# Moving elementwise work of a fused decoder layer from VectorE to ScalarE and GpSimd, with a new order of work on every engine

## The diff under test

- The third layernorm's rows, (x - mean) * rstd, were one VectorE instruction. Now VectorE computes only -mean * rstd for each row (`ln3_shift`), and ScalarE makes the rows as rstd * x + shift.
- All eight row blocks are scaled by their norms on ScalarE; before, ScalarE scaled four and VectorE four.
- The gate's second product (times `up`) and the inner smoothing go from VectorE to GpSimd. The factor 0.5 of the second product is put into the weights' scales once, ahead of the loop.
- The reciprocals of the query sums are taken for two blocks in one instruction, so that GpSimd's normalising waits for the pair.
- The lists of all four engines are in a new order. On TensorE a pass now begins in the middle of what was one, so some work there moves to the next pass by number and stays in its place in time; the two products that feed the gate, the transposes and the down product also stand differently towards each other. GpSimd does both smoothings before the query blocks 2 to 7.

The diff, cut to its core:

```diff
             def normalise(b, s):
-                pool.wait_ge(S["q_inv"], 8 * b + s + 1)
+                pool.wait_ge(S["q_inv"], 4 * b + s // 2 + 1)
...
+            def gated(fb):
+                pool.wait_ge(S["i_order"], 6 * fb + 1)
+                pool.wait_ge(S["up_ready"], fb + 1)
+                nc.gpsimd.tensor_tensor(sig[:, :], sig[:, :], up[:, :], ALU.mult).then_inc(S["gated"], 1)
+
+            def inter_smooth(fb):
+                pool.wait_ge(S["i_order"], 6 * fb + 2)
+                nc.gpsimd.tensor_tensor(xi[:, :], inter[:, :], inv_i[:, :], ALU.mult).then_inc(S["xi_ready"], 1)
...
@@ -1258,23 +1268,23 @@
                 lb, kb, b, fb, hb = i + 2, i + 1, i, i - 1, i - 2
                 if x:
                     normalise(b, 0)
+                    normalise(b, 1)
                 if f:
                     rstd3_pow(fb)
-                if x:
-                    normalise(b, 1)
-                if f:
                     smooth(fb, 0)
+                    smooth(fb, 1)
                 if x:
                     normalise(b, 2)
-                if f:
-                    smooth(fb, 1)
-                if x:
                     normalise(b, 3)
                     normalise(b, 4)
+                    normalise(b, 5)
                     heads_bias(b)
-                    normalise(b, 5)
                     normalise(b, 6)
                     normalise(b, 7)
+                if f:
+                    gated(fb)
+                    inter_smooth(fb)
+                if x:
                     norm_pow(b)
                 if f:
                     output_sum(fb)
...
+            def ln3_rows(fb):
+                act.wait_ge(S["shift3_ready"], fb + 1)
+                if counts(2 * fb):
+                    act.wait_ge(S["xs_ready"], 2 * fb)
+                nc.scalar.activation(xb[:, :], x2[:, :], ACT.Identity, scale=rstd3[:, 0:1],
+                                     bias=shift3[:, 0:1]).then_inc(S["xb_ready"], 1)
...
                 if x:
+                    query_exp(b, 3)
+                    key_out(b, 5)
+                if f:
+                    ln3_rows(fb)
+                if x:
                     key_out(b, 6)
-                    query_exp(b, 3)
+                    query_exp(b, 4)
                     query_out(b, 0)
                 if k:
                     key_exp(kb, 0)
...
-            def ln3_rows(fb):
+            def ln3_shift(fb):
                 dve.wait_ge(S["rstd3_ready"], fb + 1)
-                if counts(2 * fb):
-                    dve.wait_ge(S["xs_ready"], 2 * fb)
-                nc.vector.tensor_scalar(xb[:, :], x2[:, :], mom3[:, 0:1], rstd3[:, 0:1], ALU.subtract,
-                                        ALU.mult).then_inc(S["xb_ready"], 1)
+                if counts(fb):
+                    dve.wait_ge(S["xb_ready"], fb)
+                nc.vector.scalar_tensor_tensor(shift3[:, :], mom3[:, 0:1], -1.0, rstd3[:, :], ALU.mult,
+                                               ALU.mult).then_inc(S["shift3_ready"], 1)
...
-                nc.vector.reciprocal(qinv[:, s % RING, :], qsum[:, s % RING, :]).then_inc(S["q_inv"], 1)
+                nc.vector.reciprocal(qinv[:, s - 1:s + 1, :], qsum[:, s - 1:s + 1, :]).then_inc(S["q_inv"], 1)
...
@@ -1564,37 +1582,28 @@
                 dve.wait_ge(S["sig_ready"], fb + 1)
                 nc.vector.scalar_tensor_tensor(sig[:, :], sig[:, :], 1.0, gate[:, :], ALU.add, ALU.mult).then_inc(S["i_order"], 1)
-            def gated(fb):
-                dve.wait_ge(S["i_order"], 8 * fb + 1)
-                dve.wait_ge(S["up_ready"], fb + 1)
-                nc.vector.scalar_tensor_tensor(sig[:, :], sig[:, :], 0.5, up[:, :], ALU.mult, ALU.mult).then_inc(S["i_order"], 1)
-
             def inter_clip(fb):
-                dve.wait_ge(S["i_order"], 8 * fb + 2)
+                dve.wait_ge(S["gated"], fb + 1)
...
-            def inter_smooth(fb):
-                dve.wait_ge(S["i_order"], 8 * fb + 3)
-                nc.vector.tensor_tensor(xi[:, :], inter[:, :], inv_i[:, :], ALU.mult).then_inc(S["i_order"], 1)
...
-                code_max(xi[:, :], 2, "i_order", 8 * fb + 4)
+                dve.wait_ge(S["xi_ready"], fb + 1)
+                code_max(xi[:, :], 2, "i_order", 6 * fb + 2)
...
+                    silu_twice(fb)
+                if x:
                     query_sum(b, 7)
                     query_inverse(b, 7)
                 if f:
-                    silu_twice(fb)
-                    gated(fb)
+                    up_out(fb)
+                if k:
+                    query_max(kb, 0)
+                if f:
                     inter_clip(fb)
-                    inter_smooth(fb)
+                if k:
+                    query_take(kb, 0)
+                    query_max(kb, 1)
+                if f:
                     inter_max(fb)
-                if k:
-                    query_max(kb, 0)
-                    query_max(kb, 1)
-                if f:
                     inter_scale(fb)
                     inter_inverse(fb)
-                if k:
-                    query_take(kb, 0)
-                    query_take(kb, 1)
-                if f:
                     inter_round(fb)
                     inter_code(fb)
                 if k:
+                    query_take(kb, 1)
+                if f:
+                    code_out(fb)
+                if k:
                     query_sum(kb, 0)
-                if f:
-                    code_out(fb)
+                if x:
+                    squares_take(b)
                 if k:
                     query_max(kb, 2)
-                if x:
-                    squares_take(b)
+                if f:
+                    down_out(fb, 0)
+                    down_out(fb, 1)
+                if k:
+                    query_sum(kb, 1)
+                    query_max(kb, 3)
+                    query_take(kb, 2)
+                    query_take(kb, 3)
+                    query_inverse(kb, 1)
+                if x:
+                    normed_out(b, 0)
+
+            def vectors_ready():
+                dve.wait_ge(S["ffn_vectors"], 16 * 6)
+                nc.vector.tensor_scalar(sw_u[:, :], sw_u[:, :], 0.5, None, ALU.mult).then_inc(S["halved"], 1)
+                dve.wait_ge(S["halved"], 1)
             walk(dve, run, lambda turn: cast_pieces(dve, "dve", nc.vector.tensor_copy, turn),
-                 lambda: dve.wait_ge(S["ffn_vectors"], 16 * 6))
...
             def run(i, l, k, x, f, h):
                 lb, kb, b, fb, hb = i + 2, i + 1, i, i - 1, i - 2
+                if f:
+                    key_context(fb, 4)
+                    query_transpose(fb, 1)
+                    key_context(fb, 5)
+                if x:
+                    key_project(b, 1)
+                    context_transpose(b, 0)
+                if f:
+                    key_context(fb, 6)
+                    key_context(fb, 7)
+                    query_project(fb, 5)
+                    query_transpose(fb, 2)
+                if x:
+                    key_project(b, 2)
+                if f:
+                    query_project(fb, 6)
+                    heads(fb)
+                    query_transpose(fb, 3)
+                    query_project(fb, 7)
+                if h:
+                    code_transpose(hb, 0)
+                if x:
+                    key_project(b, 3)
+                if f:
+                    query_transpose(fb, 4)
+                if x:
+                    context_transpose(b, 1)
+                if h:
+                    feed(ba, hb, 0, wg, "gate_full")
+                    code_transpose(hb, 1)
+                if f:
+                    attended(fb, 0)
+                    query_transpose(fb, 5)
+                if h:
+                    feed(bu, hb, 1, wu, "up_full")
+                if f:
+                    query_transpose(fb, 6)
+                if x:
+                    key_transpose(b, 0)
+                    query_project(b, 0)
+                if f:
+                    query_transpose(fb, 7)
+                if x:
+                    query_project(b, 1)
+                    key_transpose(b, 1)
+                if f:
+                    attended(fb, 1)
+                if h:
+                    inter_transpose(hb)
                 if x:
                     query_project(b, 2)
                 if h:
                     down(hb, 0)
...
```

More of the change, by code:

```diff
@@ L1075, in phase_rest @@
         rstd3 = sb("rstd3", [P, 1])
+        shift3 = sb("shift3", [P, 1])
         xb = sb("xb", [P, E], BF16)
@@ L1106, in phase_rest @@
             q_norm eq_full eq_out fin_full fin_out ss_taken r_ready row_scaled0 row_scaled1 rb_full x2_ready g_bias order3 var3
-            rstd3_ready xb_ready xs_ready f_order scaled rounded codes_ready codet_full codet_out gate_full up_full gate_ready
-            up_ready sig_ready i_order codei_ready codeit_full codeit_out down_full down_taken y_ready k_order kinv_ready
```

(101 more changed lines are left out.)

75 lines of the change are left out of this document (2 added, 73 removed).

## The program it belongs to

```python
def xattn(q, k, v, Wq, Wk, Wv, Wo, bo, g):        # q: b x 128 x 1024, 8 heads of 64
    qh = einsum('bcn,oc->bon', q, Wq).reshape(b, 8, 64, -1)
    kh, vh = ...                                  # from the context, the same way
    qh = softmax(qh, axis=-2) * SCALE             # over the 64 of a head
    kh = softmax(kh, axis=-1)                     # over the 1024 columns
    context = einsum('bhdn,bhen->bhde', kh, vh)
    out = einsum('bhde,bhdn->bhen', context, qh).reshape(b, 512, -1)
    out = einsum('bcn,oc->bon', out, Wo) + bo[None, :, None]
    norm = maximum(sqrt(sum(out * out, axis=1, keepdims=True)), 1e-12)
    return out / norm * g * sqrt(128)

def dynamic_quant(x, inv_smooth):
    xs = x * inv_smooth
    scale = maximum(max(abs(xs), axis=-1, keepdims=True) / 127, 1e-8)
    return clip(round(xs / scale), -127, 127), scale

def ffn(x, ...):                                  # 1024 -> 512 -> 1024
    x = x.astype(bfloat16)
    gate = quant_gemm(*dynamic_quant(x, inv_gate), w_gate, s_wgate)
    up = quant_gemm(*dynamic_quant(x, inv_up), w_up, s_wup)
    inter = clip(silu(gate) * up, -10, 10).astype(bfloat16)
    return quant_gemm(*dynamic_quant(inter, inv_inter), w_down, s_wdown)

x = x + attn(layernorm(x), ...)
x = x + xattn(layernorm(x), ctx, ctx, ...)
x = x + ffn(layernorm(x), ...)                    # layernorm over 1024: the third
```

## Where the time went without the edit

| what | us |
|---|---|
| median of 3 runs | 2678.09 |
| lowest, highest | 2676.61, 2682.95 |
| the profiled execution's own time | 2678.79 |
| its span | 2676.9 |

### Profiler output for the unedited kernel

How to read it: one execution, slowest core, us unless ns; L and a number is a source line. 1 busy time by engine, 2 the same in 40 slices (tenths; PEclk the granted TensorE clock), 3 DMA queues, 4 the chain that set the end, 5 groups by cost and what they waited for, 6 DMA issues and landing times.

```text
span 2676.9 us, 54775 instructions
## 1 busy us (share of the span) xinstructions
PE 2504.6 (94%) x16880; PEld 1513.1 (57%) x16880; DVE 2188.6 (82%) x4294; ACT 1725.0 (64%) x4759; POOL 1097.7 (41%) x907
## 2 busy tenths in 40 slices
PE   0899999999999999995799999999999999999995
PEld 0455555555555555552466666666666666666663
DVE  6877777777777777763599999999999999999995
ACT  2656666655666665553486777767777676777763
POOL 0334444444444444442144443444434444344442
PEclk9999999999999999997899999999999999999997
DMA  5222222222222222211411111111111111111110
GB/s 192 64 86 73 92 73 94 94 94 94 71 93 74 91 94 94 94 66 61 169 40 64 48 47 47 47 63 47 47 47 47 55 47 55 47 47 47 48 55 16
DMA packets 54258, 188.90 MB, mean 71 GB/s; under 512 B 6208, under 2 KB 7616, under 8 KB 54208
## 3 DMA queue, kind: packets, MB, share of 16 engines
q1 hardware_dynamic: 54208, 188.28, 20.4%
HBM read 121.11 MB, written 67.14 MB: 70 GB/s over the span
## 4 chain that ended last, share of the span: by engine, by line
PE 40%; DVE 5%; issue 5%; ACT 1%; POOL 1%; DMA 1%; DVEq 0%; ACTq 0%; POOLq 0%; SPq 0%
PE ba L1823 6%; PE bk L1862 4%; PE bt L1802 4%; PE bt L1813 3%; PE bk L1779 2%; PE bk L1781 2%; PE bk L1780 2%; PE bq L1765 2%; PE ba L1844 2%; PE bu L1844 2%; PE bq L1767 2%; PE bq L1766 2%; PE ba L1850 1%; DVE kneg L1505 1%; PE ba L1878 1%
## 5 line engine op out<-in xcount | busy, mean ns | idle before, releaser
L515 ACT ACTIVATE prob<-prob,negmax 128x128 f32<-128x128 f32 x1024 | 396.1, 389 | 230.4 <-DVE negmax L636 230.3
L463 POOL TENSOR_TENSOR prob<-prob,rsum 128x512 f32<-128x512 f32 x256 | 318.2, 1262 | 501.8 <-DVE rsum L640 501.8
L1227 POOL TENSOR_TENSOR qe<-qe,qinv 128x512 f32<-128x512 f32 x256 | 279.5, 1097 | 437.9 <-DVE qinv L1499 437.8
L1299 ACT COPY kext<-bt 128x512 f32<-128x512 f32 x256 | 151.3, 591 | 181.7 <-PE bt L1813 177.6
L523 ACT COPY probt<-scores 128x512 f32<-128x512 f32 x256 | 147.5, 590 | 184.7 <-PE scores L930 184.6
L1823 PE MATMUL ba<-kext,cxt 128*128 128x512 f32 x512 | 252.4, 595 | 0.0
L1862 PE MATMUL bk<-gm,qet 128*128 128x128 f32 x2048 | 239.2, 275 | 0.7 <-ACT qet L1310 0.7
L1862 PEld LDWEIGHTS bk<-gm,qet 128*128 128x128 f32 x2048 | 236.2, 192 | 5.4 <-ACT qet L1310 0.9
L1310 ACT COPY qet<-bt 128x512 f32<-128x512 f32 x256 | 148.7, 581 | 108.1 <-PE bt L1802 105.3
L1304 ACT ACTIVATE qe<-qe,x_scale_q 128x512 f32<-128x512 f32 x256 | 182.0, 723 | 52.0 <-DVE qe L1488 49.7
L1480 DVE TENSOR_REDUCE qmax<-bq 128x8 f32<-128x512 f32 x256 | 172.5, 684 | 31.6 <-PE bq L1767 30.7
(11 more groups left out here) (210 smaller groups left out, 6374.6 us busy)
## 6 DMA issues: line engine op xcount, KB each, us to landing
cx_dram<-cx_out SPq DMA_DIRECT2D x32, 513.0 KB, 6.6
cx_all<-cx_dram SPq DMA_DIRECT2D x32, 513.0 KB, 3.5
xa<-x SPq DMA_DIRECT2D x32, 512.0 KB, 3.8
cx_in<-ctx SPq DMA_DIRECT2D x32, 512.0 KB, 4.5
xres<-x SPq DMA_DIRECT2D x32, 512.0 KB, 4.5
x_dram<-x SPq DMA_DIRECT2D x32, 512.0 KB, 2.9
xn_dram<-xn_all SPq DMA_DIRECT2D x32, 512.0 KB, 2.9
x_xn<-xn_dram SPq DMA_DIRECT2D x32, 512.0 KB, 4.6
```

The costliest lines, as they stand in the source:

```text
L463: nc.gpsimd.tensor_tensor(prob[:, k], prob[:, k], rsum[:, k].unsqueeze(2).to_broadcast([P, NG, P]), ALU.mult).then_inc(s_norm, 1)
L515: last = nc.scalar.activation(prob[:, k, g, :], prob[:, k, g, :], ACT.Exp, bias=negmax[:, k, g:g + 1], accum_out=psums[:, k, g:g + 1])
L1227: nc.gpsimd.tensor_tensor(e, e, qinv[:, r, :].unsqueeze(2).to_broadcast([P, XH, XD]), ALU.mult).then_inc(S["q_norm"], 1)
```

## Measured

Change in run time: -0.44%.

The changed kernel takes 2669.06 us (median of 5 runs, 2667.55 to 2670.35) against 2682.06 us for the kernel before (median of 5 runs, 2676.61 to 2683.59): a ratio of 0.9956, 95% interval 0.9942 to 0.9971. It is faster by 0.44%.

A forecast was written before the change was run, and what follows sets the result against it. TensorE was taken to set the pace, with 1.24 us idle in each 42.05 us batch; recovering 0.6 us over 32 batches gives 19 us, so 2659 us, range 2635 to 2694.

The forecast's parts named there:

- Order and moves: VectorE's 4.9 us saved per batch only let it be on time; the new order recovers 0.6 us of TensorE's idle time.
- The ceiling: TensorE's idle time, 1.24 us a batch or some 40 us over 32 batches, is about all a shorter chain can return.
- The waits for ScalarE: Part of TensorE's idle time is waiting for ScalarE to empty each transpose's one bank: 42.2 and 22.8 us in 26 batches.
- The sum: Recovering 0.6 us of TensorE idle time in each of 32 batches gives 19 us, so 2659 us.
- VectorE's relief: VectorE's work per batch falls from 38.4 to about 33.5 us, 4.9 us less, through moved work and fewer reciprocals.
- Reciprocals in pairs: On VectorE, four of eight reciprocals fall away, saving 0.8 us a batch.
- The way to the other side: Inner chain hops to GpSimd twice with 6.6 us of TensorE cover; 0.7 us more stall gives 2700 us; slower: chance 0.21.

## Afterwards

### Why the prediction was right, and where its steps were off

**The cause of the gain.** The kernel got 0.44% faster because TensorE, which sets the beat, no longer waits for the codes of the inner activation. Of 1.64 us that it lost in each batch before, 0.64 us lay around the transposes of these codes; after, 0.20 us lies there, in front of the down product, whose input VectorE copies out of PSUM just before. That is 0.44 us of the 0.49 by which a batch fell (42.05 to 41.56 us; 15.0 us over 29 batches). The other waits changed too and about cancel: 0.40 us at a query transpose and 0.22 at a key projection went, 0.26 at another query transpose and several smaller ones came. In the old order these codes, and behind them the reading of the down product's bank, hung on one stretch of VectorE's list that was busy 13.07 of 13.89 us. Leaving out 0.53 us of work inside it made each batch 0.46 us shorter. Leaving out 1.25 us outside it made the batch 0.25 us shorter, by a different wait (a key projection), and left the wait for the codes as it was. Changing only the sequence inside the stretch gained nothing (2683.84 us): the codes came in time, but the bank was read later. A swap on TensorE that took away its 0.40 us wait at a query transpose gained nothing either (2682.07 us), but it put 0.28 and 0.30 us of new waits beside it, so that it proves less.

**Order and moves.** The prediction treated the order as what cashes in on the moves. The new order with all of the work still on VectorE, but for the reciprocals in pairs, gave 0.26 of the 0.49 us a batch (2674.52 us). With the gate's second product and the inner smoothing kept on VectorE, and the layernorm's rows and the row scaling on ScalarE, it was no better (2673.92 us). So those two moves made the other 0.25 us, in the new order only: in the old order the four moves together made the kernel 2.75% slower (2753.32 us), as VectorE stood idle behind GpSimd and TensorE waited longer for ScalarE. That the layernorm's rows and the row scaling on ScalarE would help was wrong: with the inner work on VectorE the batch was 41.81 us with them and 41.79 us without, and the emptying 84.19 against 81.59 us. Whether they help beside the two moves to GpSimd, and how the 0.25 us divides between those two, was not tried.

**What the order does.** One part was not foreseen. In the old order three VectorE instructions ran into GpSimd's normalising and took 1.52, 0.97 and 1.42 us; in the new order, with the same shapes on the same engine, they took 0.81, 0.69 and 0.69 us. 0.99 us of these 1.70 us lay in the stretch that set the beat. How the 0.26 us divides between this and the other shifts of the order was not tried apart, and what sets the 41.56 us of the changed kernel is open, but for the 0.18 us that single reciprocals took off.

**The ceiling.** The prediction gave TensorE 1.24 us of idle time a batch, read from the busy time of a window that ended at 2660 us. This step was wrong: the window held the emptying of the pipeline. From 1500 to 2600 us the idle time was (1100 - 1084.21)/1100 x 42.05 = 0.60 us a batch. Busy time also hid most of what was lost: the starts of the matmuls show 1.64 us lost in a batch where it shows 0.60 us idle. The Trainium skill, "Perfetto Trace Analysis", Identifying the Most-Contended Engine, calls matmul busy time a bad measure of the distance to the limit because matmuls are pipelined; the trace here agrees, with 0.60 against 1.64 us. After the change the starts show 1.15 us lost. The busy time then reads (1100 - 1087.05)/1100 x 41.56 = 0.49 us idle, but that trace lacks the records of three matmuls in nearly every batch; with them put in at their neighbours' lengths about 0.17 us is left, an estimate. So the change of the idle time alone, 0.11 us by the records as they stand, must not be set against the 0.49 us that the batch lost.

**The waits for ScalarE.** The prediction took 42.2 and 22.8 us of waits in 26 batches for waits behind ScalarE's copies of the transposes' banks, and for a part of TensorE's idle time. Both are waits of the weight loads, which overlap matmuls. At the key transposes (42.2 us, 1.6 us a batch) the starts of the matmuls stand nowhere more than 0.06 us further apart than undisturbed. The 22.8 us are not of a transpose: they stand at the key projection, whose bank ScalarE's exponential reads, and cost 0.22 us a batch there. The transpose at which time was lost was the last query transpose (0.40 us).

**The sum.** Forecast were 0.6 us a batch for 32 batches, 19 us. The beat gave 0.49 us, 15.0 us over 29 batches. The 0.6 had no row behind it: it was about half of a ceiling that was read twice too high, and half of 0.60 us would have been 0.3 us a batch. That it came near 0.49 is luck. The prediction priced nothing for the two ends. Emptying cost 3.1 us more in the profiled runs (81.96 to 85.05 us); with the four moves undone in the new order it was 81.59 us, with only the two moves to GpSimd undone 84.19, and with single reciprocals in the changed kernel 82.59. So the new order does not lengthen it, the two moves to ScalarE do (by 2.6 us) and the two to GpSimd a little more (0.9), and single reciprocals give 2.5 us back; by what path was not followed. Filling was 1.3 us and the untouched first phase 2.1 us longer in that profile; neither is clear of noise, as the kernels with the old order differ among themselves by 4.5 us in the filling and those with the same first phase by 2.5 us in that phase. The measured 2669 us lie 10 us above the 2659 forecast.

**VectorE's relief** was put at 4.9 us a batch; it was 1019.35/1100 x 42.05 - 923.81/1100 x 41.56 = 4.1 us. Of this the reciprocals, put at 0.8, gave 41.6/26 - 26.3/26 = 0.59.

**Reciprocals in pairs** were counted as pure saving. They cost time: query block 4 waits for the sum of block 5, its normalising starts late, and TensorE waits 0.26 us a batch for it. With single reciprocals in the changed kernel that wait was gone, a batch took 41.38 us instead of 41.56, and the time was 2660.77 us, 0.68% under the kernel before instead of 0.44%. In the profiles some 7 us of this are beat and emptying; 3.7 us more lie in the first phase, which the reciprocals don't touch.

**The way to the other side** was a longer inner chain over GpSimd in a slot of 6.6 us. The slot was as short as said, but the chain fitted: from the end of the up product's reading to the codes it took 5.21 us, against 5.77 us with the same work on VectorE, because VectorE had other work to do meanwhile. The codes were ready 0.45 us before the inner transposes began. In the old order, with all four moves, that fear did come true: VectorE stood idle for 2.2 and 1.3 us in each batch at the two hops, and TensorE lost 1.56 us in front of the inner transposes.

### What to carry to other kernels

Where engines walk fixed lists, look for the stretch of one engine's list between two handovers that the pacing engine waits for, and compare its busy time with its length: here 0.53 us taken out of a stretch that was 94% busy shortened the batch by 0.46 us, 1.25 us taken out elsewhere by only 0.25, and a swap that removed one wait of the pacing engine put others in its place. Moving work to an idle engine paid here only where the giving engine had something else to do during the hop, so move and order belong together, and each part of such a bundle should be timed alone: here one part, two small instructions merged into one, made its first user wait for its second and cost about a third of what the bundle could give. Take the beat from the distance between equal events, keep the ends of a pipeline out of the window, and compare the counts of records before comparing busy times of two traces.

### What the runs showed of the hardware

A VectorE instruction that takes two SBUF tensors, and meets GpSimd's multiplication of two SBUF tensors, was not slowed in proportion here; it waited for its end. The product of 512 columns took 1.42 us beside GpSimd and 0.69 us alone, and the product of one column still 0.88 us, ending 0.02 us after GpSimd's instruction (its shortest of 32 was 0.16 us). The 512-column product ended 0.55 us after GpSimd's instruction in each of 26 batches. GpSimd paid too: two normalisings took 2.49 us there and 2.05 us apart from such work. The row instruction with one tensor input (1024 columns, float32 to bfloat16) took 1.52 us beside GpSimd and 0.81 us alone, and it too ended 0.55 us after GpSimd's. VectorE's instructions that read PSUM and its reductions showed nothing of the kind: the sums over 512 columns took 0.68 us with GpSimd and without.

The Trainium skill, "SBUF — State Buffer", Who interferes with whom, says that a VectorE instruction with two SBUF inputs contends with a GpSimd instruction that reads SBUF. Of the modes of VectorE that use both ports it says that they contend too, and that "Whoever issues first gets the shared pair for the whole instruction; the other **fully blocks** (not throttle)". The traces here agree, and show the full wait for two SBUF inputs as well: 0.88 us for one column.
